# Layer 2's linear attention with matmuls on parts of the array, and a tail by batch

## What was changed

Key features: each tile of tokens is computed by four matmuls that use 64 of the array's rows each, two for the upper half of the rows and two for the lower, into two banks. ScalarE evicts one bank, VectorE the other. Key-value products: the values become the weights (17 columns, at one of four positions of the array's columns) and the features stream, 64 columns at a time, onto a bank cleared by a matmul; the result is transposed before use. The mask is multiplied into the values by GpSimd in layer 1. Query features use 32 rows of the array each, in four positions. The norm of the stage reads `x` from PSUM, and its statistics come before the evictions of key features. The copies of heads, the transposition back and the projection go by batch, with ScalarE and VectorE taking halves.

```diff
+            def key_features(t):
+                if t in BEFORE:
+                    pe.wait_ge(kf_act.sem, kf_act.at(BEFORE[t] + 1))
+                    pe.wait_ge(kf_dve.sem, kf_dve.at(BEFORE[t] + 1))
+                for m in range(KT):
+                    for half in range(2):
+                        rows = slice(64 * half, 64 * half + 64)
+                        last = nc.tensor.matmul(ps[:, KF_BANKS[t] + half, m * 256:(m + 1) * 256],
+                                                kT[rows, m, t * P:(t + 1) * P], fm_k[rows, half * 256:(half + 1) * 256],
+                                                start=True, stop=True)
+                last.then_inc(kf_done.sem, 1)
...
+                for t in range(4 * b, 4 * b + 4):
+                    for r in range(4):
+                        h = 4 * g + r
+                        last = nc.tensor.matmul(ps[32 * r:32 * r + HD + 1, 2 + b, g * F:(g + 1) * F], values[:, t, h, :],
+                                                k_feat[:, t, h * F:(h + 1) * F], start=False, stop=True,
+                                                skip_group_check=True)
...
+            def query_features(m):
+                for r in range(4):
+                    rows = slice(32 * r, 32 * r + 32)
+                    nc.tensor.matmul(ps[:, 4 + r, :], fm_q[rows, r * P:(r + 1) * P], qT[rows, m, :],
+                                     start=True, stop=True).then_inc(qf_done.sem, 1)
...
+            for t in range(3):
+                key_features(t)
+            c.x_ready(pe)
+            for t in (3, 4):
+                key_features(t)
+            norm.tensor(pe, wait=False)
+            key_features(5)
+            key_values(0, 0)
+            key_values(0, 1)
+            key_features(6)
+            key_values(0, 2)
+            key_values(0, 3)
+            key_features(7)
+            norm.ready(pe)
+            pe.wait_ge(c.early.sem, early)
+            queries(0)
+            queries(1)
+            key_values(1, 0)
+            key_values(1, 1)
+            pe.wait_ge(kept_act.sem, kept_act.at(1))
+            query_features(0)
+            turn_key_values(0)
+            key_values(1, 2)
+            key_values(1, 3)
...
+            query_features(1)
+            turn_key_values(1)
...
+            attend(0)
+            attend(1)
...
+            norm.vector(dve, some_features(0, 2), some_features(2, 4))
...
+            for b in range(B):
+                out, src = heads_of(b, 0)
+                act.wait_ge(out_done.sem, out_done.at(b + 1))
+                nc.scalar.copy(out, src).then_inc(out_act.sem, 1)
...
+        self.nc.gpsimd.tensor_tensor(c.l2_values[:], c.l2_values[:], c.att_mask[:].unsqueeze(2).unsqueeze(3)
+                                     .broadcast_to([P, CT, H, HD + 1]), ALU.mult).then_inc(c.v_biased.sem, 1)
...
-        [lambda: l2_linear_attention(nc, c, d, norm("l2x_norm"))],
+        [lambda: l2_linear_attention(nc, c, d, norm("l2x_norm", live=True))],
```

More of the change, by code:

```diff
@@ L386, in vector @@
                 .then_inc(self.var_ready.sem, 1)
-            if self.live:
-                c.x_ready(dve)
         if self.rms:
@@ L393, in vector @@
             beside_root()
+        if self.live:
+            self.c.x_ready(dve)
         dve.wait_ge(self.rstd_ready.sem, self.rstd_ready.at(1))
@@ L925, in ffn_stage @@
         topped = sem("hid_topped", J if fp4 else 0)
-        seen_first = name in ("l0", "l2")
+        seen_first = name in ("l0", "l1", "l2")
         summed, seen = sem("summed", 2), sem("sum_seen", 2 if seen_first else 0)
@@ L1059, in _, with keep_x @@
             down(J - 1, (J - 1) % SLOTS, True)
+        def keep_x(act, half):
+            act.wait_ge(summed.sem, summed.at(half + 1))
+            if seen_first:
+                act.wait_ge(seen.sem, seen.at(half + 1))
+            nc.scalar.copy(flat(c.x[:])[:, half * 2 * D:(half + 1) * 2 * D], ps[:, 4 + half, :]).then_inc(added.sem, 1)
+        c.keep_x = keep_x
         @block.scalar
@@ L1129, in _ @@
                     keep_top(j)
[L1130 to L1134, removed]
+            if name != "l1":
+                for half in range(2 if seen_first else 1):
+                    keep_x(act, half)
         @block.gpsimd
@@ L1658, in l2_linear_attention, with sb @@
     with ExitStack() as ctx:
-        def sb(n, shape, dt=F32):
-            return ctx.enter_context(nc.sbuf_tensor("l2x_" + n, shape, dt))
+        def sb(name, shape, dt=F32):
+            return ctx.enter_context(nc.sbuf_tensor("l2x_" + name, shape, dt))
         sem = c.role
@@ L1666, in l2_linear_attention @@
         kv = sb("kv", [P, B, PAIRS, 64])
+        kvT = flat(c.h[:]).rearrange("p (b g a f) -> p b g a f", b=B, g=4, a=2)
         outT, inv, normed = flat(c.ctxT[:]).rearrange("p (g n) -> p g n", g=4), sb("inv", [P, TT, H]), c.z
         mixedT, biased = flat(c.ctx[:])[:, 0:KT * T].rearrange("p (k n) -> p k n", k=KT), c.z2
-        filled, q_done = sem("filled", 2), sem("q_done", KT)
+        filled, q_done = sem("filled", 1), sem("q_done", KT)
         kept_act, kept_dve, v_biased = sem("act_kept", 1), sem("dve_kept", 1), c.v_biased
[L1672 to L1675, removed]
+        kf_done, kf_act, kf_dve = sem("kf_done", CT), sem("kf_act", CT), sem("kf_dve", CT)
+        qf_done, qf_act, qf_dve = sem("qf_done", PAIRS), sem("qf_act", 4), sem("qf_dve", 4)
+        kv_done, kvT_kept, kv_turned, kv_placed = sem("kv_done", B), sem("kvT_kept", B), sem("kv_turned", B), sem("kv_placed", 4)
+        out_done, out_act, out_dve = sem("out_done", B), sem("out_act", B), sem("out_dve", B)
+        turned, normalised, back = sem("turned", TT), sem("normalised", TT), sem("back", B)
         back_act, back_dve = sem("back_act", 1), sem("back_dve", 1)
@@ L1679, in l2_linear_attention @@
         own = c.own
-        KF_BANKS = (6, 7, 4, 5)
+        KF_BANKS = (6, 0, 2, 4, 6, 4, 6, 4)
+        BEFORE = {4: 0, 5: 3, 6: 4, 7: 5}
         start_loads = load_l2_weights(c, d)
@@ L1692, in _ @@
         def _(pool):
+            norm.gpsimd(pool)
             c.x_ready(pool)
             nc.gpsimd.memset(kv[:], 0.0).then_inc(filled.sem, 1)
-            nc.gpsimd.memset(values[:, :, :, HD:HD + 1], 1.0).then_inc(filled.sem, 1)
-            norm.gpsimd(pool)
             c.l3_context.quantise(pool)
@@ L1700, in _ @@
         def _(pe):
[L1702 to L1713, removed]
-                    last.then_inc(kv_done.sem, 1)
@@ L1716, in _ @@
[L1716 to L1728, removed]
@@ L1729, in _ @@
-            norm.ready(pe)
-            pe.wait_ge(c.early.sem, early)
+            def key_features(t):
[9 more added lines that the diff above has]
+                last.then_inc(kf_done.sem, 1)
@@ new lines, in key_values @@
+            def key_values(b, g):
+                if g == 0:
+                    pe.wait_ge(kf_act.sem, kf_act.at(4 * b + 4))
+                    pe.wait_ge(kf_dve.sem, kf_dve.at(4 * b + 4))
+                    if b == 0:
+                        pe.wait_ge(v_biased.sem, v_biased.at(3))
+                    nc.tensor.matmul(ps[:, 2 + b, :], c.zero_bf[:, 0:P], c.zero_bf[:], start=True, stop=True,
+                                     skip_group_check=True)
[4 more added lines that the diff above has]
+                                                k_feat[:, t, h * F:(h + 1) * F], start=False, stop=True,
+                                                skip_group_check=True)
+                if g == 3:
+                    last.then_inc(kv_done.sem, 1)
@@ L1736, in queries @@
                 last.then_inc(q_done.sem, 1)
[L1737 to L1754, removed]
@@ L1755, in _, with turn_key_values @@
-            pe.wait_ge(qf_kept.sem, qf_kept.at(PAIRS))
-            for b in range(B):
-                pe.wait_ge(kv_biased.sem, kv_biased.at(2 * (b + 1)))
+            def turn_key_values(b):
+                pe.wait_ge(kvT_kept.sem, kvT_kept.at(b + 1))
+                for g in range(4):
+                    last = nc.tensor.transpose(ps[:, b, g * P:(g + 1) * P], kvT[:, b, g].rearrange("p a f -> p (a f)"),
+                                               c.ident[:])
+                last.then_inc(kv_turned.sem, 1)
@@ L1758, in _, with attend @@
+            def query_features(m):
[3 more added lines that the diff above has]
+                                     start=True, stop=True).then_inc(qf_done.sem, 1)
+            def attend(b):
+                pe.wait_ge(kv_placed.sem, kv_placed.at(2 * (b + 1)))
                 for j in range(PAIRS):
                     row = 64 * (j % 2)
-                    last = nc.tensor.matmul(ps[row:row + 64, 4 + j // 2, b * S:(b + 1) * S], kv[:, b, j, :],
-                                            q_feat[:, j, b * S:(b + 1) * S], start=True, stop=True)
+                    last = nc.tensor.matmul(ps[row:row + 64, 4 + 2 * b + j // 4, (j // 2 % 2) * S:(j // 2 % 2 + 1) * S],
```

(112 more changed lines are left out.)

## What the kernel has to compute

```python
q, k, v = heads(query, Wq, bq, Sq), heads(key, Wk, bk, Sk), heads(value, Wv, bv, Sk)
q_prime = relu(einsum('bhnd,fd->bhnf', q, Wqf))
k_prime = relu(einsum('bhnd,fd->bhnf', k, Wkf)) * attention_mask[:, None, :, None]
kv = einsum('bhnf,bhne->bhfe', k_prime, v)
qkv = einsum('bhmf,bhfe->bhme', q_prime, kv)
qk_sum = einsum('bhmf,bhf->bhm', q_prime, k_prime.sum(axis=2))[..., None]
out = qkv / (qk_sum + 1e-08)          # back to (B, Sq, 256)
return out @ Wo.T + bo
```

## Where the time went without the edit

| What | Value |
| --- | --- |
| median of 3 runs | 871.81 us (869.64 to 875.18) |
| the profiled execution, its own time | 875.8 us |
| its span in the trace | 874.0 us |
| TensorE matmul busy | 790.8 us, 90% of the span |
| VectorE busy | 544.0 us, 62% |
| ScalarE busy | 313.6 us, 36% |
| GpSimd busy | 239.2 us, 27% |
| chain that ended last, TensorE's share | 75% |
| mean granted TensorE clock | 0.969 of full speed |

### Profiler output for the unedited kernel

How to read it: one execution, slowest core, us unless ns; L and a number is a source line. 1 busy time by engine, 2 the same in 40 slices (tenths; PEclk the granted TensorE clock), 3 DMA queues, 4 the chain that set the end, 5 groups by cost and what they waited for, 6 DMA issues and landing times.

```text
span 874.0 us, 13507 instructions
## 1 busy us (share of the span) xinstructions
PE 790.8 (90%) x4742; PEld 585.9 (67%) x4742; DVE 544.0 (62%) x1172; ACT 313.6 (36%) x544; POOL 239.2 (27%) x148
## 2 busy tenths in 40 slices
PE   8689999999899999489999997999998599878998
PEld 4366888454578866378888885788886233346887
DVE  5877654577587562236565556695555578566854
ACT  1125443655533202233433433333331266613331
POOL 3504441300244334222222220244441100014441
PEclk9799999999999999889999999899999899998999
DMA  9701456000222003521111000222312000002220
GB/s 330 188 0 46 76 85 83 1 2 3 99 88 88 25 1 55 175 78 49 49 49 48 12 0 16 94 78 86 89 54 73 0 2 3 1 12 85 73 72 25
DMA packets 23138, 52.33 MB, mean 60 GB/s; under 512 B 3251, under 2 KB 7731, under 8 KB 23091
## 3 DMA queue, kind: packets, MB, share of 16 engines
q1 hardware_dynamic: 23091, 51.71, 21.6%
HBM read 49.01 MB, written 2.49 MB: 59 GB/s over the span
## 4 chain that ended last, share of the span: by engine, by line
PE 75%; DVE 12%; issue 4%; ACT 3%; POOL 3%; DMA 1%; SPq 1%; DVEq 0%; POOLq 0%; ACTq 0%
PE ps L1019 21%; PE ps L1030 11%; PE ps L2005 3%; PE ps L1968 3%; PE ps L1994 3%; PE ps L1395 2%; PE ps L1446 2%; PE ps L1921 2%; PE ps L1383 2%; PE ps L1922 2%; PE ps L1923 2%; PE ps L1705 2%; PE ps L1426 2%; PE ps L1710 2%; PE ps L1003 1%
## 5 line engine op out<-in xcount | busy, mean ns | idle before, releaser
L2047 POOL TENSOR_TENSOR l2a_w_rest<-l2a_w,l2a_w_top 128x1536 fp32r<-128x1536 f32 (+1 forms) x16 | 37.9, 2369 | 145.1 <-ACT l2a_w_top L2073 117.0
L336 POOL TENSOR_TENSOR norm_rstd<-norm_var,minus_half 128x4 f32<-128x4 f32 (+1 forms) x10 | 11.3, 1127 | 236.0 <-DVE norm_var L385 215.9
L1140 POOL TENSOR_TENSOR l2f_w_rest<-slots,l2f_w_top 128x768 fp32r<-128x768 f32 x25 | 48.2, 1932 | 67.3 <-ACT l2f_w_top L1070 54.2
L1535 DVE TENSOR_REDUCE l3x_top<-ps 128x1 f32<-128x512 f32 x64 | 43.4, 689 | 16.5 <-PE ps L1395 16.3
L1535 DVE TENSOR_REDUCE l1x_top<-ps 128x1 f32<-128x384 f32 x64 | 39.0, 622 | 16.2 <-PE ps L1399 16.1
L2157 DVE COPY l_kT<-ps 128x384 f32<-128x384 f32 x32 | 16.3, 552 | 42.7 <-PE ps L1980 42.7
L1140 POOL TENSOR_TENSOR l3f_w_rest<-slots,l3f_w_top 128x768 fp32r<-128x768 f32 x16 | 30.6, 1920 | 38.8 <-ACT l3f_w_top L1070 32.9
L1140 POOL TENSOR_TENSOR l0f_w_rest<-slots,l0f_w_top 128x768 fp32r<-128x768 f32 x16 | 30.7, 1924 | 38.3 <-ACT l0f_w_top L1070 36.8
L1019 PE MATMUL ps<-h_top,l2f_w_top 128*128 128x512 f32 x100 | 39.8, 398 | 0.3 <-POOL l2f_w_rest L1140 0.3
L1019 PE MATMUL ps<-h_top,l2f_w_rest 128*128 128x512 f32 x100 | 39.6, 396 | 0.0
L1019 PE MATMUL ps<-h_rest,l2f_w_top 128*128 128x512 f32 x100 | 39.4, 394 | 0.0
(11 more groups left out here) (450 smaller groups left out, 2450.1 us busy)
## 6 DMA issues: line engine op xcount, KB each, us to landing
slots<-in_moe_w SPq DMA_DIRECT2D x55, 384.0 KB, 3.1
l2a_w<-in_l2a_w SPq DMA_DIRECT2D x8, 768.0 KB, 4.3
k_stack<-in_fp_w SPq DMA_DIRECT2D x8, 384.0 KB, 12.3
k_stack<-l0x_k_bounce SPq DMA_DIRECT2D x12, 256.0 KB
l2a_w<-in_l2a_w SPq DMA_DIRECT2D x8, 256.0 KB, 3.2
z<-in_fp_s SPq DMA_DIRECT2D x4, 384.0 KB
k_stack<-in_fp_s SPq DMA_DIRECT2D x4, 384.0 KB
l0x_k_bounce<-l0x_k_parts SPq DMA_DIRECT2D x3, 512.0 KB, 5.0
```

The source lines that it names most:

```text
L1140: nc.gpsimd.tensor_tensor(w_rest[:, slot, :], slots[:, slot, :], w_top[:, slot, :], ALU.subtract)\
L1535: V.tensor_reduce(top[:, 2 * b + half, h:h + 1], ps[:, bank, 0:width], AX.X, ALU.max)\
L2047: nc.gpsimd.tensor_tensor(w_rest[:, slot, lo:hi], w[:, slot, lo:hi], w_top[:, slot, lo:hi], ALU.subtract).then_inc(cut.sem, 2)
```

## Measured

Faster: a run takes 0.86% less time than it did.

| | before | after |
| --- | --- | --- |
| median of 19 runs each | 872.63 us (869.64 to 875.49) | 864.7 us (860.12 to 869.57) |
| ratio to before | | 0.9914, 95% interval 0.9897 to 0.9931 |
| span of the profiled execution | 874.0 us | 862.0 us |
| layer 2's attention: last feed-forward matmul to last projection matmul | 57.6 us | 40.1 us |
| from there to the next stage's first projection matmul | 12.95 us | 20.11 us |

The change makes the kernel 7.9 us faster. The attention stage alone became 17.5 us shorter; 7.2 us of that were lost in the step to the next stage, and 1.7 us in layer 1.

What follows compares the result with a forecast made beforehand. TensorE's back-to-back matmuls were taken to set the end of layer 2's attention. Savings of 17.4 us, hidden copies (2.06 us each) and 0.5 us from the tail, against 2.2 us of added matmuls and 4.5 us of waits, gave 859 us (852 to 868).

Steps and rivals of the forecast that it cites:

- The prediction's sum: Layer 2's attention: matmul savings and smaller gains, less added matmuls and new waits, make about 13 us less.
- Tiles of the array side by side: Layer 2's attention, TensorE: tiles run in parallel, so features and key-values take 17.5 us in all, 17.4 us less.
- New waits for evictions: Layer 2's attention: evictions, on two engines but in shorter intervals, add 4.5 us of waits.
- The mask goes to GpSimd in layer 1, off the path: Layer 1: multiplication by the mask moves to GpSimd, off the path, with no cost counted.
- The rival: Layer 2's attention: tiles go one after another, no matmul gain, about 4 us more, 876 us; no separate chance given.

## Review

### Why the prediction was right in its sign and too large

The prediction was 859 us, a gain of 13 us, within 852 to 868; measured were 864.7 us, a gain of 7.9 us. The likeliest outcome by its chances, faster by over 1% (0.72), did not come: the ratio was 0.9914 (0.9897 to 0.9931), within 1%, to which it had given 0.23.

**Main cause.** The matmuls on parts of the array shortened layer 2's attention from 57.6 to 40.1 us, 17.5 us, and the kernel got only 7.9 us of it, chiefly because the stage ended before its successor's weights had been asked for. SyncE issues its transfers one after another, and ahead of these weights stood the copy of layer 3's keys, which waits until 338 us for GpSimd. The weights were issued at 344.68 instead of about 333.6 us, ScalarE waited 7.01 us for them, and the step to the next stage grew from 12.95 to 20.11 us. With that one load moved ahead of the copy, the step took 12.99 us and the kernel 857.75 us.

**Luck in the total.** That the forecast is no more than some 5 us off is partly luck, since its errors went against each other. The prediction's sum makes the stage 13 us shorter; it became 17.5 us shorter, and 20.0 us with the load moved ahead, where the granted clock stayed at 1.00. Against that, 7.2 us behind the stage and 1.7 us in layer 1 were not in the sum at all.

**Tiles of the array side by side.** The prediction took this from the column tiles of the kernel before and assumed it for row tiles. It holds for both. At a granted clock of 1.00, the key features take 1.06 us for the 8 records of a tile of tokens, about 8.5 us in all, where 13.7 us stood before (predicted 7). Key-value products: 1.02 us for 64 records, 4.1 us instead of 13.7 (predicted 8, from 0.03 us a record, a floor that no row shows; 0.016 us was measured). Query features: 2.1 us instead of 7.5 (predicted 2.5). That is 20.2 us less, against 17.4 predicted. With the query features alone put back on all rows, and the weights' load early, the stage became 4.5 us longer, which shows the part of the 32-row tiles directly; for the key features' 64-row tiles there is only the trace. The Trainium skill, "TensorEngine Tiling (Array Packing)", section "Key Properties", says that different tiles can load weights and multiply in parallel; the trace agrees, with 0.016 us a key-value record.

**New waits for evictions.** Put at 4.5 us, against 2.06 us of copies that TensorE would no longer wait for, so 2.4 us more idle time. That was about 2 us too much. TensorE stood idle for 4.1 us of the stage before (57.60 us less 53.53 busy), 4.2 us after (40.12 less 35.96) and 4.6 us with the load moved ahead (37.61 less 32.97). The longest wait after, 2.30 us, was not for an eviction of features but for the normalised `x`, which was late because GpSimd took its root 4.03 us after the variance was ready.

**What failed: the sum stopped at the end of the stage.** It took each microsecond of TensorE's time in the stage as one of the kernel's. That was true in the kernel before, whose SyncE issued the weights the moment the attention products were done. It ceased to hold once the stage was about 10 us shorter (17.5 less 7.2), when SyncE was still busy with the keys. With the query features back on all rows the changed kernel took 865.1 us against 864.7 (0.9886 and 0.9914 of the kernel before): matmuls that are worth 4.5 us when the weights are early were free.

**What failed too: "The mask goes to GpSimd in layer 1, off the path".** GpSimd was idle there, but VectorE was not. The mask's multiplication ran from 156.12 to 159.94 us, and a VectorE operation of 0.17 us took 1.96 us, until GpSimd was done. Without the mask layer 1's attention took 85.44 us, with it 87.12. The Trainium skill, "SBUF — State Buffer", section "SBUF: two separate sides", says that VectorE in some of its operations and GpSimd lock a shared pair of ports for a whole instruction, and the other blocks; the trace agrees, with the two ends 0.02 us apart. No run shows whether this operation is of the kind that takes the lock.

The terms close, by the two profiles from the root of layer 1's norm on: the stage -17.5, the step behind it +7.2, layer 1's attention +1.7, small differences elsewhere +1.7 that are not explained, in all -6.9 us against -7.9 by the medians.

**The rival** was that tiles go one after another, 876 us. It is refuted by the 256 key-value records, which take about 4 us at a granted clock of 1.00 where the rival has 13.7, and by the key features' 8.5 us where it has 13.7 again.

### What to carry to other kernels

A stage that gets much shorter overtakes whatever was hidden behind it: before the gain is summed, look up for every load and every other engine's work that the next stage needs when it could start, and what stands ahead of it in its queue. An engine that is idle is not free either: GpSimd's work can hold up VectorE, and an order that puts a short critical operation behind a special one pays for the gap between them.

### What the runs showed of the hardware

- After the reduction over partitions GpSimd took 6.8 to 7.6 us until its next arithmetic instruction, in the changed kernel and in the runs with one edit each (7.55 us after; 7.04 with the load moved; 6.77 without the mask; 6.99 with the reduction moved, there before a multiplication instead of the root, whose inputs were ready for the last 3.9 us). In the kernel before, a fill came 2.30 us after the reduction and the root long after, so the gap cost nothing. The Trainium skill, "GPSIMD Engine Reference", section "Instruction dispatch", gives about 6 us for the first call to freshly loaded code, with no instruction visible in a profile. That is near the gaps, but no run here shows that it is such a load.
- TensorE's clock fell to half in the middle of the stage in two of the profiles and not in others whose idle times were much the same. In the changed kernel the granted clock was 0.50, the lower level of 1.2 GHz, from 310.0 to 314.3 us, and 0.53 up to 316.7 us: the transposes of the norm took 1.97 us and the next tile of key features 2.08 us instead of 1.06. Without the mask that tile took 1.93 us, at 0.54. With the load moved and the query features on all rows (the third pair of rows) the transposes took 1.40 us, the tile 1.13 us, and the clock was 1.00 in the whole stage (rows of TensorE's timeline, in this order):

```profile
310.02 1.97 PE L440 MATMUL ps<-ident,h 128*128 128x128 f32 x8 [2.30 <-DVE h L401]
312.26 2.08 PE L1716 MATMUL ps<-feature_maps,l_kT 64*128 64x256 f32 x8 [0.28 <-DVE l2x_k_feat L1876]
...
310.09 1.40 PE L440 MATMUL ps<-ident,h 128*128 128x128 f32 x8 [1.49 <-DVE h L401]
312.34 1.93 PE L1716 MATMUL ps<-feature_maps,l_kT 64*128 64x256 f32 x8 [0.85 <-DVE l2x_k_feat L1876]
...
310.04 1.40 PE L440 MATMUL ps<-ident,h 128*128 128x128 f32 x8 [1.86 <-DVE h L401]
312.29 1.13 PE L1715 MATMUL ps<-feature_maps,l_kT 64*128 64x256 f32 x8 [0.85 <-DVE l2x_k_feat L1875]
```

  The idle time before the transposes does not sort them: the clock fell after 2.30 and after 1.49 us, and stayed after 1.86 us. So what made it fall is open; that TensorE stood waiting just before is all the rows show. The half clock is most of the 2.5 us between the stage's 40.1 us and the 37.6 us with the load moved. In the step to the next stage, where TensorE is idle most of the time, the granted clock was 0.58 to 0.63 in every kernel.
